# First stage of an 8-core transformer kernel: resident weights, projections between the steps of a tile, outputs with features on the partitions

## The edit

All weights of the first stage get SBUF tensors of their own: q, k and v (`wqkv`) and the output projection (`wout`) are loaded once, k first, then v, q and out. For tiles 0 to 7, k is projected straight to token rows. From tile 8 on, TensorE's program puts six "filler" units (a q or k projection of 128 features for a whole block, or half a tile's v) of the next block between the steps of each tile. The attention gives its output with features on the partitions, so the tile is not transposed before the output projection. The biases of q and k are added at eviction by ScalarE and VectorE in place of a matmul row each. Statistics are by `bn_stats`; the power -1/2, the residual addition and the layernorm for the next stage are GpSimd's. That layernorm is written to a new tensor `xln_d`, and layer 0 of stage B loads it and no longer normalises.

The core of the diff (removed: the loop over blocks of the old stage, whose functions are above):

```diff
-    for b in range(len(A_BLOCKS)):
-        for ni in range(qk_lo(b), 16):
-            ...
-            e.dma_start(out=p.wqk_buf[:, ring, :, :],
-                        in_=p.w_qkvT_d[:, ni * TIL:(ni + 1) * TIL].rearrange("(a p) b -> p a b", p=TIL)
+    pool_causal(p, e, w)
 ...
+def pool_causal(p, e, w):
 ...
+    for col, got in ((1, "wk_in"), (2, "wv_in"), (0, "wq_in")):
+        for half in range(2):
+            c = slice(col * D + half * 512, col * D + (half + 1) * 512)
+            e.dma_start(out=p.wqkv[:, :, c], in_=p.w_qkvT_d[:, c].rearrange("(a p) n -> p a n", p=TIL)
+                        ).then_inc(*S[got].up16("A"))
+    e.dma_start(out=p.wout[:], in_=p.w_outT_d.rearrange("(a p) n -> p a n", p=TIL)).then_inc(*S["wo_in"].up16("A"))
 ...
+    def residual(t):
+        rstd(1, S["dve"].at(("A", t, "ovar")), ("A", t, "ors"))
 ...
+        e.tensor_scalar(p.nb_a[:], p.mv_a[:, 1, 0:1], p.rs_a[:, 1:2], p.minus_one[:], op0=ALU.mult,
+                        op1=ALU.mult).then_inc(*P.up(("A", t, "nb")))
+        w.wait_ge(*S["act_evicted"].at(("A", t, "t")))
+        w.wait_ge(*S["xr_in%d" % (t % 3)].at(("A", t)))
+        e.tensor_tensor(p.xr[:, t % 3, :], p.xr[:, t % 3, :], p.ynorm_a[:], op=ALU.add).then_inc(*P.up(("A", t, "x1")))
+    def norm(t):
+        rstd(2, S["dve"].at(("A", t, "x1var")), ("A", t, "x1rs"))
 ...
+        e.tensor_scalar(p.xl[:], p.xr[:, t % 3, :], p.mv_a[:, 2, 0:1], p.rs_a[:, 2:3], op0=ALU.subtract,
+                        op1=ALU.mult).then_inc(*P.up(("A", t, "xl")))
 ...
+def pe_causal(p, e, w):
 ...
+    def feature_unit(b, col, c):
+        w.wait_ge(*S["act_evicted"].at(("A", 4 * b + 3, "xhT")))
+        w.wait_ge(*S["wq_in" if col == 0 else "wk_in"].at("A"))
+        out = next_bank(S["act_evicted"].at(("Ab", b, "q", c)) if col == 0 else S["dve"].at(("Ab", b, "k", c)))
+        c0 = col * D + c * TIL
+        for d in range(8):
+            mm = e.matmul(out, p.wqkv[:, d, c0:c0 + TIL], p.xhT_a[:, b % 2, d, :], start=(d == 0), stop=(d == 7))
 ...
+    def scores(t, g0):
 ...
+                if t > X1_LO:
+                    w.wait_ge(*S["act_evicted"].at(("A", t - 1, "t")))
 ...
+    def attend(t, half):
 ...
+                out = p.POT[o:o + 64, half, hh * TIL:(hh + 1) * TIL]
+                e.matmul(out, p.v_a[:, b, t % 4, h * 64:(h + 1) * 64], p.sTm[:, g, hh, :], start=True, stop=False,
+                         tile_position=(0, o))
+                mm = e.matmul(out, p.state[o:o + 64, (t - 1) % 2, q * 64:(q + 1) * 64], p.qT_a[o:o + 64, b, q, sl],
+                              start=False, stop=True, tile_position=(o, o))
 ...
+    for u in range(8):
+        for nh in range(2):
+            token_rows(u, 1, nh, "wk_in", p.ones_a[:], S["dve"].at(("A", u, "kt", nh)))
+        for nh in range(2):
+            v_unit(u, nh)
+        if u:
+            state_update(u - 1)
+        x_transposes(u + 2)
 ...
+    for t in range(X1_LO, NT):
+        b, ii = t // 4, t % 4
+        f = 6 * ii
+        filler(b + 1, f)
+        if t + 8 < NT:
+            p.x_done = t + 8
+            x_transposes(t + 8)
+        filler(b + 1, f + 1)
+        scores(t, 0)
+        filler(b + 1, f + 2)
+        if ii >= 2 and b + 1 < NT // 4:
+            k_transposes(4 * (b + 1) + 2 * (ii - 2))
+        attend(t, 0)
+        scores(t, 2)
+        filler(b + 1, f + 3)
+        state_update(t)
+        if ii >= 2 and b + 1 < NT // 4:
+            k_transposes(4 * (b + 1) + 2 * (ii - 2) + 1)
+        filler(b + 1, f + 4)
+        attend(t, 1)
+        filler(b + 1, f + 5)
+        project_out(t)
 ...
 def act_ffn_attn(p, e, w, l):
 ...
     def prep(j):
-        if l == 0:
-            act_squares(p, e, w, p.XW[:, j % XWN, :], 0, S["x_in%d" % (j % XWN)].at(("B", l, j)), ("B", l, j, "sq"))
-            act_sqrt(p, e, w, slice(0, 1), ("B", l, j))
-            w.wait_ge(*S["dve"].at(("B", l, j, "norm")))
-        else:
-            w.wait_ge(*S["a2_in%d" % (j % 4)].at(("B", l, j)))
+        w.wait_ge(*S["a2_in%d" % (j % 4)].at(("B", l, j)))
```

VectorE's part in the steady state, in the order of its program:

```diff
+    for t in range(X1_LO, NT):
 ...
+        if t > X1_LO:
+            out_stats(t - 1)
+        filler(b, f)
+        if t + 9 < NT:
+            x_stats(t + 9)
+        filler(b, f + 1)
+        mask(t, 0)
+        mask(t, 1)
+        if t + 9 < NT:
+            x_norm(t + 9)
+        filler(b, f + 2)
 ...
+        mask(t, 2)
+        mask(t, 3)
+        filler(b, f + 3)
 ...
+        state_add(t)
+        filler(b, f + 4)
+        if t > X1_LO:
+            x1_stats(t - 1)
+        filler(b, f + 5)
```

More of the change, by code:

```diff
@@ L69 @@
     "act_evicted", "act_stat", "act_gate",
-    "pool_rstd",
+    "pool",
     "dve",
@@ L78 @@
     "y_out",
+    "xa_in0", "xa_in1", "xa_in2", "xr_in0", "xr_in1", "xr_in2",
+    "x1_out0", "x1_out1", "x1_out2", "xl_out",
+    "wk_in", "wv_in", "wq_in", "wo_in", "bias_in",
     "const_in", "cast_in", "table_in", "mask_in",
@@ L105, in __init__ @@
         self.causalT_d = din("causalT", [TIL, TIL])
+        self.bq_d = din("bq_col", [TIL, 8])
+        self.bk_d = din("bk_col", [TIL, 8])
         self.fpart_d = din("fpart", [TIL, NT])
@@ L134, in __init__ @@
         self.x1_d = dint("x1_d", [NTOK, D])
+        self.xln_d = dint("xln_d", [NTOK, D])
         self.y_d = dint("y_d", [NTOK, D])
@@ L142, in __init__ @@
         with contextlib.ExitStack() as scope:
+            self.causal_tensors(scope.enter_context)
+        with contextlib.ExitStack() as scope:
             self.ffn_tensors(scope.enter_context)
@@ L366, in pool_program @@
                     ).then_inc(*S["w2_in"].up16(("C", l)))
-        e.memset(p.minus_half[:], -0.5).then_inc(*S["pool_rstd"].up(("C", l)))
-        w.wait_ge(*S["pool_rstd"].at(("C", l)))
+        e.memset(p.minus_half[:], -0.5).then_inc(*S["pool"].up(("C", l)))
+        w.wait_ge(*S["pool"].at(("C", l)))
         for tiles in ffn_blocks(l):
@@ L397, in pool_program, with rstd @@
     w.wait_ge(*S["wres_in"].now())
+def pool_causal(p, e, w):
+    S, P = p.S, p.S["pool"]
+    e.dma_start(out=p.bias_r[:, 0:3 * D], in_=p.b_qkv_d).then_inc(*S["bias_in"].up16(None))
+    e.dma_start(out=p.bias_r[:, 3 * D:4 * D], in_=p.b_out_d).then_inc(*S["bias_in"].up16("A"))
+    for col, got in ((1, "wk_in"), (2, "wv_in"), (0, "wq_in")):
[4 more added lines that the diff above has]
+    e.dma_start(out=p.wout[:], in_=p.w_outT_d.rearrange("(a p) n -> p a n", p=TIL)).then_inc(*S["wo_in"].up16("A"))
+    e.memset(p.minus_one[:], -1.0)
+    e.memset(p.half_a[:], -0.5).then_inc(*P.up(("A", "half")))
+    w.wait_ge(*P.now())
+    def rstd(k, ready, event):
+        w.wait_ge(*ready)
+        e.tensor_tensor(p.rs_a[:, k:k + 1], p.mv_a[:, k, 1:2], p.half_a[:], op=ALU.pow).then_inc(*P.up(event))
+    def residual(t):
+        rstd(1, S["dve"].at(("A", t, "ovar")), ("A", t, "ors"))
+        w.wait_ge(*P.now())
+        if t > X1_LO:
[7 more added lines that the diff above has]
+        rstd(2, S["dve"].at(("A", t, "x1var")), ("A", t, "x1rs"))
+        w.wait_ge(*P.now())
+        if t > X1_LO:
+            w.wait_ge(*S["xl_out"].at(("A", t - 1)))
+        e.tensor_scalar(p.xl[:], p.xr[:, t % 3, :], p.mv_a[:, 2, 0:1], p.rs_a[:, 2:3], op0=ALU.subtract,
+                        op1=ALU.mult).then_inc(*P.up(("A", t, "xl")))
+    for u in range(17):
+        rstd(0, S["dve"].at(("A", u, "var")), ("A", u, "rs"))
+    for t in range(X1_LO, NT):
+        if t > X1_LO:
+            residual(t - 1)
+        if t + 9 < NT:
+            rstd(0, S["dve"].at(("A", t + 9, "var")), ("A", t + 9, "rs"))
+        if t > X1_LO:
+            norm(t - 1)
+    residual(NT - 1)
+    norm(NT - 1)
 def stage_end(p, w, e, n):
@@ L411, in sync_program @@
     w.wait_ge(*S["const_in"].at("fpart"))
-    e.dma_start(out=p.causalT[:], in_=p.causalT_d).then_inc(*S["const_in"].up16("causalT"))
+    sync_causal(p, e, w)
+    stage_end(p, w, e, 1)
     def load_x(j, src, tag):
-        if (tag, j - XWN) in loaded and (tag != "A" or j - XWN >= X1_LO):
+        if (tag, j - XWN) in loaded:
             w.wait_ge(*S["x_out%d" % (j % XWN)].at((tag, j - XWN)))
@@ L426, in sync_program @@
     loaded = set()
[L427 to L434, removed]
-            else:
[L436 to L443, removed]
     for l in range(2):
         e.dma_start(out=p.qs4[:], in_=p.qs4_d[l]).then_inc(*S["const_in"].up16(("qs4", l)))
-        src, kv_lo = (p.x1_d, X1_LO) if l == 0 else (p.xl2_d, 12)
+        src, kv_lo = (p.xln_d, X1_LO) if l == 0 else (p.xl2_d, 12)
         blocks = ffn_attn_blocks(l)
@@ L456, in sync_program @@
             for j in tiles:
-                if l == 0:
[L458 to L468, removed]
+                if j - 4 >= kv_lo:
+                    w.wait_ge(*S["act_evicted"].at(("B", l, j - 4, "h")))
+                    if j - 4 >= Q_LO[l]:
+                        w.wait_ge(*S["dve"].at(("B", l, j - 4, "y", 1)))
+                e.dma_start(out=p.A2W[:, j % 4, :], in_=src[j * TIL:(j + 1) * TIL, :]
+                            ).then_inc(*S["a2_in%d" % (j % 4)].up16(("B", l, j)))
```

(226 more changed lines are left out.)

395 lines of the change are left out of this document (149 added, 246 removed).

## The computation

```
qkv = layernorm(x) @ Wqkv.T + b        # 16 heads of 64, k scaled by 1/8
y   = ((q k^T) * causal) v             # chunked: inside a tile, plus q @ (sum of k^T v before it)
x   = x + layernorm(y @ out_w.T + out_b)
```

## Baseline

| what | value |
|---|---|
| time, median of 3 runs | 7650.21 us (7561.92 to 7658.61) |
| the profiled execution's own time / its span | 7567.2 us / 7565.7 us |
| busy share of the span: TensorE, VectorE, ScalarE, GpSimd | 49%, 37%, 17%, 4% |
| spans of the 8 cores in it | 7464.8 to 7565.7 us |
| weights of q and k loaded in the first stage | 112 transfers of 256 KB, 4.7 us to landing |

### One profiled run, no edit

One profiled execution on the slowest core, in us unless ns is written; L12 is line 12 of the kernel. 1 busy time (PEld: TensorE's weight loads), 2 busy tenths in 40 slices (PEclk: granted clock), 3 DMA queues, 4 the chain that ended last, 5 costly groups with the idle time before them and its releaser, 6 DMA issues.

```text
span 7565.7 us, 60298 instructions; the slowest of 8 cores (7464.8 to 7565.7 us)
## 1 busy us (share of the span) xinstructions
PE 3740.3 (49%) x19165; PEld 1691.3 (22%) x19165; DVE 2780.8 (37%) x5467; ACT 1298.2 (17%) x2900; POOL 284.1 (4%) x394
## 2 busy tenths in 40 slices
PE   5665555623343333499933333359953243443233
PEld 2222222211121111244411112123521111111111
DVE  2222233235445444322234444432233433334333
ACT  0011111011121121111112111110111322222222
POOL 1000000000000000000000000000001000000100
PEclk8777666765555555699965555569976565665566
DMA  5222221220000000621020000061134021220310
GB/s 84 28 39 45 42 36 33 27 55 6 21 27 6 20 25 6 111 56 62 31 59 8 23 23 10 21 115 53 51 134 78 17 34 23 28 34 9 49 49 36
DMA packets 314487, 305.50 MB, mean 40 GB/s; under 512 B 216542, under 2 KB 252782, under 8 KB 314178
## 3 DMA queue, kind: packets, MB, share of 16 engines
q0 software_dynamic: 248480, 103.04, 12.0%
q1 hardware_dynamic: 65698, 198.61, 7.4%
HBM read 326.50 MB, written 78.12 MB: 53 GB/s over the span
## 4 chain that ended last, share of the span: by engine, by line
PE 40%; DVE 27%; ACT 11%; DMA 10%; issue 9%; DVEq 1%; POOL 1%; ACTq 0%; SPq 0%; another core or an unknown queue 0%; POOLq 0%
PE PS_T L575 6%; PE PS_P L863 5%; PE PS_G L847 4%; PE PS_A L847 4%; ACT PTA L1107 4%; DMA wqk_buf<-w_l0a_qkvT 3%; DVE PTA L1441 3%; DVE stat L1444 3%; ACT PTA L1159 2%; PE PS_MM L747 2%; DVE EXT L1452 2%; PE PS_S L747 2%; PE PS_MM L656 2%; PE PS_MM L809 2%; DVE PTA L1571 2%
## 5 line engine op out<-in xcount | busy, mean ns | idle before, releaser
L575 PE MATMUL PS_T<-identb_s,PTA 128*128 128x128 bf16 x2024 | 304.4, 298 | 895.0 <-ACT PTA L1107 615.3
L575 PE MATMUL PS_T<-identb_s,o_tok 128*128 128x128 bf16 x816 | 95.2, 289 | 814.0 <-ACT o_tok L998 677.0
L1107 ACT ACTIVATE PTA<-PTA,stat 128x640 bf16<-128x640 f32 x296 | 245.0, 828 | 1118.8 <-DVE stat L1444 1118.6
L575 PEld LDWEIGHTS PS_T<-identb_s,PTA 128*128 128x128 bf16 x2024 | 170.8, 123 | 1084.2 <-issue 1084.2
L847 PE MATMUL PS_G<-hT,w 128*128 128x512 bf16 (+3 forms) x1760 | 397.8, 370 | 27.5 <-DVE pT L1515 24.8
L847 PE MATMUL PS_A<-hT,w 128*128 128x512 bf16 (+3 forms) x1760 | 392.3, 366 | 0.0
L863 PE MATMUL PS_P<-w,pT 128*128 128x512 bf16 x1628 | 374.5, 382 | 13.8 <-DMA w<-w_ffn_w 13.8
L1515 DVE SCALAR_TENSOR_TENSOR pT<-PS_A,b1a_c,gelu 128x512 bf16<-128x512 f32 (+1 forms) x220 | 155.8, 710 | 480.1 <-ACT gelu L1130 480.0
L1130 ACT ACTIVATE gelu<-PS_G,b1g_c 128x512 f32<-128x512 f32 (+1 forms) x220 | 144.2, 655 | 935.9 <-PE PS_A L847 880.6
L575 PEld LDWEIGHTS PS_T<-identb_s,o_tok 128*128 128x128 bf16 x816 | 72.2, 130 | 850.0 <-issue 848.9
L1444 DVE TENSOR_REDUCE stat<-PTA 128x1 f32<-128x640 f32 x296 | 242.8, 820 | 32.0 <-DVE PTA L1441 1.8
(11 more groups left out here) (230 smaller groups left out, 6121.9 us busy)
## 6 DMA issues: line engine op xcount, KB each, us to landing
XW<-x_d SPq DMA_DIRECT2D x58, 512.0 KB, 6.4
wqk_buf<-w_l0a_qkvT POOLq DMA_DIRECT2D x112, 256.0 KB, 4.7
x_d<-XW SPq DMA_DIRECT2D x41, 512.0 KB, 2.6
w<-w_ffn_w POOLq DMA_DIRECT2D x20, 1024.0 KB, 57.0
y_d<-ynorm SPq DMA_DIRECT2D x37, 512.0 KB, 2.6
res<-y_d SPq DMA_DIRECT2D x37, 512.0 KB, 5.8
hs<-y_d SPq DMA_DIRECT2D x73, 256.0 KB, 6.4
XW<-xin SPq DMA_DIRECT2D x32, 512.0 KB, 3.6
```

The lines of the kernel that those rows point to most:

```text
L575: last = e.transpose(out, src(c), p.identb[:])
L1107: e.activation(p.Pm[:], p.Sm[:], AF.Exp, bias=p.stat2[:, 40:41], scale=1.0, accum_out=p.stat[:, 40:41]).then_inc(*S["act_gate"].up(("B", l ...
```

## Timing with the edit

Run time went down by 11.8%.

| | before | after |
|---|---|---|
| median of the runs | 7654.41 us (7561.92 to 7693.52, 4 runs) | 6709.09 us (6685.57 to 6727.85, 4 runs) |
| the profiled execution's own time / its span | 7567.2 / 7565.7 us | 6722.9 / 6721.3 us |
| first stage, to stage B's first load (core 5, the one profiled) | 0 to 1519.6 us | 0 to 847.7 us |
| stage B, layer 0, to the feed-forward's first load (core 5) | 1519.6 to 3102.9: 1583 us | 847.7 to 2254.6: 1407 us |
| weights of q, k, v in the first stage | 112 transfers for q and k, 8 for v | 6 transfers in all |

The ratio is 0.8819 (95% interval 0.8715 to 0.8923).

A forecast was written before the change was run, and what follows sets the result against it. The prediction took the first stage to be bounded by TensorE's waits, which also keep its clock low. From 7567 us it took 685 for that stage and 75 for stage B, giving 6807, forecast as 6810 us, between 6600 and 7050.

The forecast's parts named there:

- The stage is bounded by TensorE's waits, for streamed weights and for evictions, masks and statistics of the same tile.: First stage, 0 to 1529 us: no engine full; TensorE waits 92 + 87 us for streamed weights, and uncovered for same-tile work.
- 615 us of TensorE's work at full clock are left, busy 85% at a clock near 0.9, 845 us with 40 us at the start.: First stage: 615 / (0.85 x 0.9) = 804 us plus 40 us before the first weights, 845 in all, saving 685.
- the busy share: First stage: TensorE expected busy 85% at a clock near 0.9, where it was busy 118 of 200 us.
- The 40 us: Start of the first stage: 40 us allowed before the first weights are there, added to 804 us.
- The transposes of the outputs go out and the attention's columns double.: First stage: with 112 bias matmuls (25 us) also out, TensorE's work goes from 640 to 615 us at full clock.
- In stage B the normalisation leaves each tile's chain, 3.8 us 24 times, 91 us at most, of which 75 are counted.: Stage B: normalisation leaves the head of each tile's chain, 3.8 us 24 times, at most 91 us, 75 counted.
- It ends slower if the loop over statistics, GpSimd's power and ScalarE's eviction takes 68 us a tile.: First stage, output projection to next scores: 24 x 68 + 170 is 1800 us, kernel 7760; chance of slower 0.01.

## Afterwards

### Why the prediction was right

The forecast was 6810 us, between 6600 and 7050; the kernel took 6709 us. The main cause of the gain is that TensorE no longer waits in the first stage: its waits there fall from 619 to 92 us, and the stage from 1520 to 848 us on the profiled core. Of these 672 us, 527 are waits; nearly all of the rest is busy time of TensorE (889 to 738 us), most of it from a higher granted clock (0.72 to 0.83 over the stage). The rest of the gain is in the stage behind it, stage B, 176 us, from which the change takes a normalisation.

*The stage is bounded by TensorE's waits, for streamed weights and for evictions, masks and statistics of the same tile.* Right, and the runs give the parts. On medians over the cores the stage ends at 1511 us before and at 805 us after. Resident weights alone, put into the kernel before, brought 232 us. Running the next block's projections in one go in place of between the steps cost 159 us; one mask buffer and one group at a time in place of two groups ahead of two masks cost a further 129 us; and normalising and transposing the next four tiles at a block's head in place of one a tile, nine ahead, a further 77 us (by the kernel's time, one run each). The remaining 706 - 232 - 159 - 129 - 77 = 109 us were not tried apart. The traces place about half of them ahead of tile 8, whose first attention matmul starts at 244 us with resident weights alone and at 191 us in the changed kernel (medians); the rest lies in the tiles from there on, among the bias matmuls, the copies of k to tokens, the layout of the outputs and the order of a tile's steps.

*615 us of TensorE's work at full clock are left, busy 85% at a clock near 0.9, 845 us with 40 us at the start.* The work held: the profiled core was busy 737.5 us of the stage at a granted clock of 0.83, and 737.5 x 0.83 = 612 us. That the stage took 848 us there is partly luck, two errors that cancel: behind the first 40 us this core was busy 90%, but at a clock of 0.82, as it is one of two cores with a low clock. On core 1, which is neither of the two, the share was 89% at 0.89 and the stage ended at 806 us, near the median of 805, so that the busy share was set 4 or 5 points too low. The 40 us stood on no row of the kernel before; the first weights were there at 32 us. Waits cost twice in this stage, once as waits and once as a lower clock: the stage was granted 0.72 before and 0.91 in the changed kernel (core 3), 0.78 with all projections of a block in one go, and resident weights alone brought 232 us though only 166 us of waits went. The Trainium skill ("TensorE: Matmul & The Clock Gate", section "What's actually happening") has the throttled state as the default, which activity releases. The rows of the profiled core agree, 0.71 at 59% busy before (600 to 800 us), 0.98 at 96% busy after (200 to 300 us), but not between 400 and 500 us, where it has 0.76 at 99% busy (see the last section).

*The transposes of the outputs go out and the attention's columns double.* Both true, and the prediction took nothing off or on for the pair. With the outputs by token again, in the changed kernel, the stage ended at 791 in place of 805 us: on one core, the new layout saves 41 us of transposes and waits and costs 38 us more in the attention's matmuls, so of the three things the change is named for, this one brought nothing that can be measured. In the kernel before, TensorE waited 65 us for the copies of these transposes; what the layout would be worth without the projections between the steps was not tried.

*In stage B the normalisation leaves each tile's chain, 3.8 us 24 times, 91 us at most, of which 75 are counted.* This is the term that was mis-sized: it brought 176 us on the profiled core, and with the normalisation put back alone stage B was again at 1590 us. I took the chain's own length for its cost. But it began only after VectorE had evicted the last piece of the tile before, so TensorE waited 173.8 / 23 = 7.6 us a tile, and the projections behind it took longer (201 us of matmuls before, 162 after, in four groups on the profiled core; with the normalisation put back alone they took as long as before). The two differences, 138 us of waits and 39 us of matmuls, are the 176 us. Now the copy of the next tile runs beside TensorE's last matmuls, the wait is 36 us in all, and the tiles of a block follow each other after 7.4 us, not 15 to 16. The term was 101 us too small, which is more than the whole difference between the sum, 6807 us, and the profiled execution, 6723 us.

*It ends slower if the loop over statistics, GpSimd's power and ScalarE's eviction takes 68 us a tile.* The loop takes about 5 us from the output projection's end to the next scores, and units of the next block cover nearly all of it: 32 us are waited for in 24 tiles, 20 of them in the last four, which have no units.

### What to carry to other kernels

When TensorE's program is a line of short steps that each wait for another engine, put the independent matmuls of the next block between them, prepare that block's operands several tiles ahead and let two groups go before the first is needed: each of these was worth 77 to 159 us of a stage of 1511 us, and with the shorter waits the granted clock rose too (0.78 to 0.91 for the first). Size a step that leaves a loop by how long the bottleneck engine waits for it, not by its own duration: an engine that runs its program in order may start it late. A layout that saves a transpose costs its matmuls' extra columns: count both, and count the wait for the transposed copy as it is in the new kernel, not in the old.

### What the runs showed of the hardware that was not expected

Two cores of one die were granted less than the others, with no wait to account for it. Between 400 and 500 us of the changed kernel core 5 was busy 98.79 of 100 us at a granted clock of 0.76, core 4 98.27 at 0.75, and core 6 of the same die 93.76 at 0.95. Eight projection matmuls mostly took 2.27 us on core 5, against 1.90 us on core 6. First the timeline of core 5, then that of core 6:

```profile
424.04 2.27 PE L746 MATMUL PM<-xhT_a,wqkv 128*128 128x512 bf16 x8
```

```profile
419.48 1.90 PE L746 MATMUL PM<-xhT_a,wqkv 128*128 128x512 bf16 x8
```

The two levels (1.2 and 2.4 GHz) stand side by side on core 3 of the run in which a block's projections go in one piece, 3.57 us for eight such matmuls behind a wait and 1.90 us for the next eight:

```profile
507.61 3.57 PE L809 MATMUL PSC<-wout,oT_a 128*128 128x512 bf16 x8 [0.84 <-ACT oT_a L1144]
...
511.45 1.90 PE L809 MATMUL PSC<-wout,oT_a 128*128 128x512 bf16 x8
```

So 2.27 us, with no idle time before it, is neither of them. The Trainium skill ("TensorE: Matmul & The Clock Gate", section "Seeing it yourself") tells of a current limit that takes a whole die to 1.95 GHz once three of its cores run dense matmuls. The size is near what cores 4 and 5 show, 1.90 / 2.27 = 0.84 of the full speed where 1.95 of 2.4 GHz is 0.81, but the rest of the die did not share it, and the feed-forward stage, dense on all eight cores, was granted 0.98 or 0.99 on each of them (2350 to 2850 us). The first stage of cores 4 and 5 ended at 849 and 848 us, that of the others at 796 to 812. Other runs show the same, on another pair of neighbouring cores each time: with resident weights alone cores 6 and 7 (1319 us each against 1278 to 1284), with a block's projections in one piece cores 0 and 1 (993 and 990 us against 964 to 969), with 2.27 us for eight matmuls there too. What sets it stays open.

Half the columns did not halve an attention matmul: 768 of them took 196 us with 128 columns and 158 us with 64.
